# Two attentions and an expert layer on one core: a softmax normalisation moved from POOL to DVE, with a new order of the second attention

## What was changed

`normalised(b)` leaves POOL's program and is written, with the same waits, into DVE's: for batch 0 between the last two weightings of batch 1, for batch 1 after all weightings of batch 2, for batches 2 and 3 within the second attention. The order of chunks, evacuations, transposes and output products of the second attention is changed on TensorE, ACT and DVE. Some waits on exponentials move with them. The operations themselves stay the same.

```diff
 POOL
-            def normalised(b):
-                pool.wait_ge(s["zinv_spread"], 64 * (b + 1))
-                pool.wait_ge(s["o_evac"], 2 * (b + 1))
-                pool.tensor_tensor(ob[b % 2][:], ob[b % 2][:], spread[:], ALU.mult).then_inc(s["on_ready"], 1)
...
-            normalised(0)
             rstd_of_y(0)
             group_rstd(0)
-            normalised(1)
...
-            normalised(2)
+            rstd_of_y(2)
             values2_in_place(0)
-            rstd_of_y(2)
             group_rstd(2)
-            normalised(3)
 DVE
+            def normalised(b):
+                dve.wait_ge(s["zinv_spread"], 64 * (b + 1))
+                dve.wait_ge(s["o_evac"], 2 * (b + 1))
+                v.tensor_tensor(ob[b % 2][:], ob[b % 2][:], spread[:], ALU.mult).then_inc(s["on_ready"], 1)
...
             for b in range(2):
-                for c in range(2, 6):
+                for c in range(2, 5):
                     weigh(b, c)
+                if b:
+                    normalised(b - 1)
+                weigh(b, 5)
                 weigh(b + 1, 0)
                 inverse_sums(b)
...
             weigh_with_group(2, 0)
+            normalised(1)
             group_head_sums(0)
...
             group_head_sums(1)
+            normalised(2)
             group_normalised(1)
...
             operands_out(1, 1)
+            normalised(3)
             group_head_sums(2)
...
+            operands_out(3, 0)
             weighted_outputs(1)
-            operands_out(3, 0)
             operands_out(3, 1)
 ACT, end of the second attention
-            turned(2)
+            turned(1)
             act.wait_ge(s["pv2_done"], 8)
             act.wait_ge(s["o2_turned"], 3)
+            evacuate2(3, 1)
+            turned(2)
             evacuate2(3, 0)
-            evacuate2(3, 1)
 TensorE, end of the second attention
             scores2(3, 3)
-            out_product2(1)
             pe.wait_ge(s["exp2_done"], 21)
             scores2(3, 4)
             pe.wait_ge(s["exp2_done"], 22)
             scores2(3, 5)
+            pe.wait_ge(s["o2_evac"], 6)
+            values2(3, 0)
+            pe.wait_ge(s["exp2_done"], 24)
+            values2(3, 1)
+            out_product2(1)
             pe.wait_ge(s["ao_ready"], 2)
             turn_outputs(2)
-            pe.wait_ge(s["exp2_done"], 24)
-            pe.wait_ge(s["o2_evac"], 6)
-            values2(3, 1)
             turn_back(2)
             out_product2(2)
-            values2(3, 0)
```

More of the change, by code:

```diff
@@ L610, in _ @@
             act.wait_ge(s["z_done"], 8)
+            chunk2(0, 3)
+            act.wait_ge(s["qk2_chunk"], 5)
+            chunk2(0, 5)
+            act.wait_ge(s["qk2_chunk"], 6)
             chunk2(0, 4)
[L612 to L615, removed]
             act.wait_ge(s["qk2_chunk"], 7)
@@ L619, in _ @@
             evacuate2(0, 0)
+            act.wait_ge(s["qk2_chunk"], 8)
+            chunk2(1, 0)
             group_read(2)
             group_values(2)
+            group_squares(2)
             act.wait_ge(s["pv2_done"], 2)
             evacuate2(0, 1)
[L624 to L627, removed]
             act.wait_ge(s["qk2_chunk"], 9)
             chunk2(1, 2)
-            act.wait_ge(s["qk2_chunk"], 10)
-            chunk2(1, 4)
+            group_roots(2)
             act.wait_ge(s["qk2_chunk"], 11)
             chunk2(1, 3)
+            chunk2(1, 4)
             act.wait_ge(s["qk2_chunk"], 12)
@@ L644, in _ @@
             group_read(3)
+            group_values(3)
             group_squares(3)
-            group_values(3)
             act.wait_ge(s["qk2_chunk"], 14)
@@ L650, in _ @@
             act.wait_ge(s["qk2_chunk"], 15)
+            chunk2(2, 3)
+            act.wait_ge(s["qk2_chunk"], 16)
             chunk2(2, 1)
-            act.wait_ge(s["qk2_chunk"], 16)
-            chunk2(2, 3)
             act.wait_ge(s["qk2_chunk"], 17)
+            chunk2(2, 5)
+            act.wait_ge(s["qk2_chunk"], 18)
             chunk2(2, 4)
-            act.wait_ge(s["qk2_chunk"], 18)
-            chunk2(2, 5)
+            act.wait_ge(s["qk2_chunk"], 19)
             act.wait_ge(s["pv2_done"], 5)
+            chunk2(3, 0)
+            act.wait_ge(s["pv2_done"], 6)
             act.wait_ge(s["o2_turned"], 2)
+            evacuate2(2, 1)
             evacuate2(2, 0)
[L661 to L665, removed]
             act.wait_ge(s["qk2_chunk"], 20)
@@ L1079, in _ @@
             stats_y(2)
+            operands_out(1, 0)
             scaled_y(2)
             group_sums(2)
-            operands_out(1, 0)
             group_scaled(2)
@@ L1502, in _ @@
             pe.wait_ge(s["operands2_ready"], 1)
+            turn_parts(0, 1)
             pe.wait_ge(s["v2_done"], 2)
             scores2(0, 0)
-            turn_parts(0, 1)
             sums(3, 1)
@@ L1511, in _ @@
             out_product(2)
-            pe.wait_ge(s["exp2_done"], 2)
-            scores2(0, 4)
             pe.wait_ge(s["exp2_done"], 3)
             scores2(0, 3)
+            turn_parts(1, 0)
             pe.wait_ge(s["exp2_done"], 4)
-            turn_parts(1, 0)
-            pe.wait_ge(s["exp2_done"], 5)
             scores2(0, 5)
+            pe.wait_ge(s["operands2_ready"], 3)
+            scores2(0, 4)
             values2(0, 0)
             pe.wait_ge(s["exp2_done"], 6)
-            values2(0, 1)
+            scores2(1, 1)
+            scores2(1, 0)
             pe.wait_ge(s["y_norm"], 3)
             turn2(2)
-            pe.wait_ge(s["operands2_ready"], 3)
-            scores2(1, 1)
+            pe.wait_ge(s["exp2_done"], 7)
+            turn_parts(1, 1)
             pe.wait_ge(s["zmax_done"], 4)
             project2(2)
-            pe.wait_ge(s["exp2_done"], 7)
-            turn_parts(1, 1)
-            scores2(1, 0)
+            values2(0, 1)
+            pe.wait_ge(s["exp2_done"], 8)
+            scores2(1, 2)
             pe.wait_ge(s["raw_ready"], 3)
@@ L1534, in _ @@
             turn_outputs(0)
-            pe.wait_ge(s["exp2_done"], 8)
-            scores2(1, 2)
             pe.wait_ge(s["operands2_ready"], 4)
             scores2(1, 4)
+            pe.wait_ge(s["exp2_done"], 9)
+            scores2(1, 3)
             pe.wait_ge(s["ao_ready"], 1)
             out_product(3)
-            pe.wait_ge(s["exp2_done"], 9)
-            scores2(1, 3)
             pe.wait_ge(s["exp2_done"], 10)
+            scores2(1, 5)
+            pe.wait_ge(s["exp2_done"], 11)
             turn_parts(2, 0)
-            pe.wait_ge(s["exp2_done"], 11)
-            scores2(1, 5)
             pe.wait_ge(s["o2_evac"], 1)
@@ L1549, in _ @@
             pe.wait_ge(s["operands2_ready"], 5)
-            turn_parts(2, 1)
-            turn_back(0)
             pe.wait_ge(s["exp2_done"], 12)
             scores2(2, 0)
+            turn_parts(2, 1)
             pe.wait_ge(s["o2_evac"], 2)
@@ L1557, in _ @@
             turn2(3)
+            turn_back(0)
             pe.wait_ge(s["operands2_ready"], 6)
@@ L1562, in _ @@
             scores2(2, 2)
+            pe.wait_ge(s["exp2_done"], 14)
+            scores2(2, 3)
             pe.wait_ge(s["raw_ready"], 4)
@@ L1565, in _ @@
             scores2(2, 1)
-            pe.wait_ge(s["exp2_done"], 14)
-            scores2(2, 3)
+            pe.wait_ge(s["exp2_done"], 15)
+            scores2(2, 5)
+            pe.wait_ge(s["exp2_done"], 16)
+            scores2(2, 4)
+            pe.wait_ge(s["o2_evac"], 3)
+            values2(2, 0)
             pe.wait_ge(s["hT2_ready"], 4)
             turn_outputs(1)
[L1570 to L1576, removed]
+            pe.wait_ge(s["exp2_done"], 18)
             turn_parts(3, 0)
-            pe.wait_ge(s["exp2_done"], 18)
             pe.wait_ge(s["o2_evac"], 4)
             values2(2, 1)
-            turn_back(1)
             pe.wait_ge(s["operands2_ready"], 7)
@@ L1586, in _ @@
             scores2(3, 2)
+            turn_back(1)
             pe.wait_ge(s["operands2_ready"], 8)
```

## What the kernel has to compute

```python
def first(x, mask, ...):                 # x: (4, 256, 128)
    xn = ln(x, g_norm)
    q = (xn @ Wq).reshape(b, n, 16, 64).transpose(0, 2, 1, 3)
    k, v = split(xn @ Wkv)               # one head of 64, null key and value put in front
    sim = einsum('bhid,bjd->bhij', l2norm(q) * q_scale, l2norm(k) * k_scale) * 8.0
    attn = softmax(where(causal & mask, sim + bias, neg))
    out = einsum('bhij,bjd->bhid', attn, v).transpose(0, 2, 1, 3).reshape(b, n, 1024)
    return ln(out @ Wout, g_out)         # y

def second(x, ...):                      # x = first(...)
    h = _rms(x, n1_w)
    q, k, v = _rms(heads(wq)), _rms(heads(wk)), heads(wv)    # 16 heads of 8
    attn = softmax(causal(einsum('bhqd,bhkd->bhqk', q, k) * 8 ** -0.5))
    x = x + masked((attn @ v) @ wo.T)
    xf = _rms(x, n2_w)
    return x + masked(sum over 4 experts of top-2 gate weight * expert(xf))

x = x + second(first(x))
```

## The kernel as it stood

| | before |
|---|---|
| time, median of 3 runs | 267.05 us |
| the profiled execution | 266.71 us, span 265.0 us |
| busy share PE, DVE, ACT, POOL | 83%, 59%, 46%, 28% |
| chain that ended last, by engine | PE 54%, DVE 25%, ACT 9%, POOL 5% |
| multiplication by the inverse sums (L391, POOL) | starts at 86.4, 105.0, 129.8 and 151.0 us |

### Its profile

One profiled execution on the slowest core, in us unless ns is written; L12 is line 12 of the kernel. 1 busy time (PEld: TensorE's weight loads), 2 busy tenths in 40 slices (PEclk: granted clock), 3 DMA queues, 4 the chain that ended last, 5 costly groups with the idle time before them and its releaser, 6 DMA issues.

```text
span 265.0 us, 4786 instructions
## 1 busy us (share of the span) xinstructions
PE 219.2 (83%) x1906; PEld 147.1 (56%) x1906; DVE 157.4 (59%) x336; ACT 121.6 (46%) x177; POOL 73.0 (28%) x78
## 2 busy tenths in 40 slices
PE   0387886688978999988799999888848988999992
PEld 0243443534434555473567576445537876898992
DVE  2998699545292478598688588384152154842323
ACT  0307696875453543525436474594630431523330
POOL 3616679940000614603531351100030030000000
PEclk9999999999999999999999999999985896899999
DMA  6900082000015025003302500000000000000000
GB/s 224 390 1 0 6 249 69 4 1 2 0 32 149 2 49 133 0 2 102 80 0 65 118 0 2 0 2 2 0 1 2 0 0 0 1 22 20 0 20 20
DMA packets 10068, 11.75 MB, mean 44 GB/s; under 512 B 928, under 2 KB 9648, under 8 KB 9792
## 3 DMA queue, kind: packets, MB, share of 16 engines
q1 hardware_dynamic: 10048, 11.47, 14.9%
HBM read 10.38 MB, written 1.09 MB: 43 GB/s over the span
## 4 chain that ended last, share of the span: by engine, by line
PE 54%; DVE 25%; ACT 9%; POOL 5%; issue 3%; DMA 2%; POOLq 0%; DVEq 0%; SPq 0%; ACTq 0%
PE banks L1623 14%; PE banks L1333 6%; DVE probs L945 4%; PE banks L1300 4%; PE banks L1660 3%; PE banks L1435 3%; ACT probs L595 3%; PE banks L1228 3%; PE banks L1353 3%; PE banks L1361 3%; PE banks L1395 3%; PE banks L1376 2%; DMA rows<-in_rows 2%; ACT probs L557 2%; DVE xc L900 2%
## 5 line engine op out<-in xcount | busy, mean ns | idle before, releaser
L945 DVE TENSOR_TENSOR probs<-probs,eb 128x1024 f32<-128x1024 f32 x24 | 29.7, 1253 | 22.3 <-ACT probs L557 22.3
L595 ACT ACTIVATE probs<-banks,shift 128x1024 f32<-128x1024 f32 x24 | 25.9, 1113 | 13.2 <-PE banks L1418 13.1
L557 ACT ACTIVATE probs<-banks,key_shift 128x1024 f32<-128x1024 f32 x24 | 25.9, 1112 | 11.9 <-PE banks L1300 11.6
L1300 PE MATMUL banks<-qt,kT 64*128 64x512 f32 x96 | 25.3, 628 | 2.6 <-ACT probs L557 2.1
L1333 PE MATMUL banks<-probs,kvt 128*64 128x512 f32 (+1 forms) x128 | 23.3, 496 | 4.5 <-DVE probs L945 4.4
L362 POOL TENSOR_TENSOR qin<-qss,minus_half 128x16 f32<-128x16 f32 x8 | 23.1, 2902 | 7.1 <-DVE qss L784 7.0
L1623 PE MATMUL banks<-keys_space,wb 128*128 (+1 forms) x72 | 21.0, 448 | 0.0
L391 POOL TENSOR_TENSOR o_raw<-o_raw,spread 128x2048 f32<-128x2048 f32 x2 | 9.3, 4674 | 33.2 <-DMA spread<-softmax_inverse_sums 33.2
L686 ACT ACTIVATE o_raw<-banks 128x512 f32<-128x512 f32 x12 | 7.2, 597 | 23.2 <-PE banks L1623 23.2
L1178 DVE SCALAR_TENSOR_TENSOR x<-banks,ga,x 128x96 f32 (+1 forms) x32 | 10.2, 318 | 12.9 <-PE banks L1660 8.9
L1228 PE MATMUL banks<-wa,on 128*128 128x512 f32 x32 | 16.8, 649 | 1.2 <-DVE spread L790 1.2
(11 more groups left out here) (213 smaller groups left out, 428.6 us busy)
## 6 DMA issues: line engine op xcount, KB each, us to landing
spread<-softmax_inverse_sums SPq DMA_DIRECT2D x16, 256.0 KB, 5.8
eb<-bias_table SPq DMA_DIRECT2D x4, 512.0 KB, 6.2
wb<-in_wb SPq DMA_DIRECT2D x1, 1842.0 KB, 10.3
wa<-in_wa SPq DMA_DIRECT2D x1, 1160.0 KB, 6.7
x<-in_x SPq DMA_DIRECT2D x1, 512.0 KB, 4.0
softmax_inverse_sums<-zin SPq DMA_DIRECT2D x4, 128.0 KB, 1.7
out<-x SPq DMA_DIRECT2D x4, 128.0 KB, 1.8
rows<-in_rows SPq DMA_DIRECT2D x1, 456.0 KB, 5.0
```

Of the source, the lines that this page charges most:

```text
L557: nc_.activation(pb[c], sc[:, 1024 * (c % 2):1024 * (c % 2 + 1)], ACT.Exp, bias=key_shift[:, b, k:k + 1]).then_inc(s["exp_done"], 1)
L595: nc_.activation(pb[c], sc[:, 1024 * SLOT[c]:1024 * (SLOT[c] + 1)], ACT.Exp, bias=shift2[:, 3:4]).then_inc(s["exp2_done"], 1)
L945: v.tensor_tensor(p, p, w, ALU.mult).then_inc(s["mult_done"], 1)
L1300: last = mm(out.rearrange("p (m i) -> p m i", m=rhs.shape[1]), lhs, rhs, start=True, stop=True)
```

## On the chip

Slower: a run takes 3.7% more time than it did.

| | before | after |
|---|---|---|
| time, median of 10 runs | 267.08 us | 276.51 us |
| ratio, 95% interval | | 1.0372, 1.0341 to 1.0404 |
| profiled execution, its span | 266.71, 265.0 us | 276.61, 274.9 us |

A forecast was written before the change was run, and what follows sets the result against it. The prediction took the chain through DVE's weighting of the probabilities into the value matmuls as the bound where the change acts first. Sum: 267 + 5.7 + 1 - 1.2 + 2 + 2.5 - 3 = 274 us, range 268.5 to 279.

The forecast's parts named there:

- The first term: Second batch's last weighting on DVE: slips from 83.18 to 88.9 us behind the first moved multiplication, 5.7 us more.
- The clock: TensorE after standing idle over 5 us behind the late weighting: about 1 us more allowed for a lower clock.
- POOL's silence: Small head scaling on DVE: falls from 1.42 towards 0.20 us with POOL quiet, 1.2 us back.
- The middle of the second attention: Third and fourth multiplications add about 2 us on DVE; the new order may recover 3 us of TensorE's idle time.
- The forecast's other outcome, 263 us: Not slower if nearly all idle time of 130 to 200 us closes and DVE speeds up; faster by over 1%: 0.08.
- The end: Second attention's end: output products of two batches follow the last value matmuls in series, about 2.5 us more.

## Looking back

### Why the prediction was right

**The outcome.** A slowdown to 274 us, 268.5 to 279, was forecast; 276.51 us were measured, against 267.08 before. The main cause is the place of the first moved multiplication: it stands in DVE's program ahead of a weighting that TensorE waits for, and must itself wait until 86.2 us for the inverse sums to come back from DRAM. With this multiplication put one weighting later and nothing else changed, the kernel took 268.5 us, 8.0 us less. The second cause is the new order at the second attention's end: with that put back alone the kernel took 273.2 us, 3.3 us less. The two are more than the loss because a quiet POOL gives 1.2 us back. With both put back it took 265.75 us, 0.9975 of the kernel before (0.9937 to 1.0013).

**The first term, a wait and not a busy time: right.** The forecast was that the weighting behind the first moved multiplication slips from 83.18 to 88.9 us, 5.7 us. It started at 88.40, 5.2 us late: about 3 us of waiting past the time at which it could have started, and 2.29 us of multiplying. The row that told it was POOL's: all four times POOL had been idle until the transfer landed, first at 86.4 us. On POOL that first wait had held nothing up: TensorE's product behind it started at 91.48 us, and what it waited for last was ACT. Moved into DVE's program it holds back all that is written behind it. The added busy time would have been a poor guide: four times about 2.28 us are 9.1 us, close to the 9.4 us lost, but with the same work one place further on 8.0 us of the loss were gone.

**The clock: right in kind, half the size.** About 1 us was allowed for a lower clock behind TensorE's idle stretch; it was 2.1 us. TensorE was idle for 6.25 us before the value matmuls, the granted clock was 0.72 from 85 to 90 us and 0.60 from 90 to 95, that is, for a time at 1.2 instead of 2.4 GHz, and the value stage took 5.09 in place of 2.98 us. With seven needless matmuls in the idle stretch the clock stayed at 1.00, the first eight value matmuls took 1.51 us in place of 2.83, and the way to the gating was 2.1 us shorter. The Trainium skill says the same in "TensorE: Matmul & The Clock Gate", Part 1: "the default state is throttled, and activity releases the throttle"; the trace agrees, with a granted clock of 0.60 behind the idle stretch and 1.00 where it was filled.

**POOL's silence: right.** The forecast was that the small head scaling on DVE (one multiplication and addition on 128x64 numbers) falls from 1.42 to 0.20 us once POOL no longer multiplies beside it, giving back 1.2 us. It took 0.20 us, and the delay against the kernel before fell from 7.3 to 6.1 us there. With both costly places put back, the kernel was 1.2 us ahead of the kernel before soon after this point. The traces fit a conflict of the two engines. In the kernel before, POOL multiplied from 104.97 for 5.32 us, until 110.29, and the head scaling that was begun at 108.92 ended at 110.34, with it; a reduction of DVE begun at 108.20 wasn't lengthened (0.69 us, as at 171.85 us, where POOL was quiet):

```profile
86.36 4.55 POOL L391 TENSOR_TENSOR o_raw<-o_raw,spread 128x2048 f32<-128x2048 f32 x1 [30.50 <-DMA spread<-softmax_inverse_sums]
...
104.97 5.32 POOL L391 TENSOR_TENSOR on<-on,spread 128x2048 f32<-128x2048 f32 x1 [2.21 <-DMA spread<-softmax_inverse_sums]
...
89.70 2.31 DVE L945 TENSOR_TENSOR probs<-probs,eb 128x1024 f32<-128x1024 f32 x1 [5.29 <-ACT probs L557]
```

These are two rows of POOL's timeline before and one of DVE's. The Trainium skill has this as an exclusive lock, in "SBUF — State Buffer", Who interferes with whom: DVE and GpSimd share a pair of ports, and of certain instructions the one that comes second waits until the first is through. The trace agrees: besides the scaling, a weighting of DVE begun at 89.70, while POOL multiplied from 86.36 to 90.91, took 2.31 in place of 1.23 us. With the head scalings of the next two batches (0.82 and 0.64 us in place of 0.19) these shorter times together are 3.4 us of DVE's busy time, most of the reason why it grew by only 5.5 us and not by the 9.1 us of the four multiplications.

**The middle of the second attention: wrong, and the largest miss.** 2 us were forecast as lost to the third and fourth multiplication on DVE, and 3 us as won by the new order from TensorE's idle time, together a gain of 1 us. The delay went from 6.2 to 6.5 us between the second group's transposes (the start of the second attention's preparation of the second batch on TensorE) and the last score chunk, a loss of 0.3 us. The step that failed is the gain: between these two points TensorE idled 4.5 us before (59.90 us, 55.38 of them busy) and 5.2 us after (60.23 and 55.01), so the new order won none of it on balance. The forecast's other outcome, 263 us, needed nearly all the idle time of 130 to 200 us to close (9.8 us there, 9.7 by its windows), and it fell with this. The third multiplication stands on the chain, from 140.13 us for 2.28; the fourth doesn't. How the loss splits between the multiplications and the order wasn't tried.

**The end: right, a little small.** 2.5 us were forecast for the two batches' output products in series behind the last value matmuls; it was 3.2 us by the delays, and with the order of the end alone put back the kernel took 3.3 us less. The chain there is one of short steps on three engines, and the new order puts one more round of them (product, sum, transposes, inverse, weighting) behind the last exponentials.

**The sum.** 5.2 + 2.1 - 1.2 + 0.3 + 3.2 is 9.6 us, and some 0.3 us more is in the small steps between and behind, of 9.9 us by which the spans differ. The forecast summed to 7: the first term was 0.5 us too large, and the clock 1.1, the middle 1.3 and the end 0.7 us too small. So the errors mostly point one way, and it isn't by their cancelling that the forecast came near.

### What to carry to other kernels

When an operation is moved to another engine, its waits move with it. So first read until when the old engine waited, and for what, and see where on the new engine that moment falls; the busy time is second. An operation that waits for a transfer belongs behind the work that other engines are waiting for: one place further on, the same multiplication fell into DVE's idle time, and the kernel took 8.0 us less. And a stall of TensorE can cost more than its length: here the matmuls behind it ran at the lower clock for a time, for 2.1 us more.

### What the runs showed of the hardware that had not been expected

- An idle stretch of 6.25 us cost TensorE 2.1 us more behind it, at a granted clock of 0.60. Filled with 6.28 us of needless matmuls, whose products nobody reads, the value matmuls behind it took 1.51 and 1.49 us for eight, as in the kernel before.
- A 128x512 matmul of 32-bit numbers with 128 rows and columns of weights took about 0.88 us there, eleven of them 9.71 us: each appears as two rows in the trace. The filling had been sized at about 0.6 us each.
- DVE multiplied 128x2048 numbers in 2.29 us, where POOL took 4.55 us, and 5.32 us where a weighting of DVE, begun before it, ran until 0.9 us into it.
